# A vision transformer block with two sets of experts: held rows, routing in pieces, three weight sets

## The chip, the cores and the metric

The kernel runs on one core of a Trainium2 chip. The metric is the time of one execution on the device in microseconds (us); the number that counts is the median over runs. Engines are TensorE (PE in the rows; its weight loads are PEld), VectorE (DVE), ScalarE (ACT), GpSimd (POOL) and SyncE (SP, which only issues transfers). A "q" behind an engine's name is its instruction queue: issues of transfers, register work, semaphores. SBUF is the memory on the chip, PSUM the accumulators of TensorE.

## The reference, cut to what matters

64 images of 3x224x224 become 196 patches each, plus a class token: 197 tokens of 192 numbers. One attention layer with 12 heads follows, then a layer of experts:

```python
h = _L0_tok_ref(x, ...)                       # patches @ W, position, layer norm
h = h + _L0_attn_ref(_layernorm(h), ...)      # q, k, v, rotary, causal softmax, projection
h = h + _L0_ffn_ref(_layernorm(h), ...)
# inside _L0_ffn_ref, N = 64 * 197 tokens, EC = 4 common and 4 unique experts:
pc = softmax(h @ Wsc + bsc); pmax_c = max(pc); route_c = argmax(pc)
dropped = _drop_mask(route_c, pmax_c, capacity)   # not among the N/4 highest pmax of its expert
pu = softmax(h @ Wsu + bsu);                      route_u = argmax(pu)
out = common(h, route_c) + dropped * unique(h, route_u)
# each expert: gelu(x @ W1 + b1) @ W2 + b2, 192 -> 768 -> 192
```

Every token goes through one common expert. Those that exceed an expert's capacity also go through one unique expert. Which tokens are dropped is known only when all tokens are routed.

## The kernel before, in words

All products are done in fp32r, a format with fewer bits than float32. To keep float32's precision each operand is split into a high part (a cast) and a low part (value minus high part), and a product is three: high·high, high·low, low·high (`split3`, lines 174 to 176).

*Attention.* A loop of 64 images plus `LAST` = 7 steps. In step n each engine works on several images at different depths (`i(0)` is image n, `i(6)` is image n−6), and each engine runs its own list of calls in the order in which `step` of that engine writes it. Semaphores alone tie the engines. ScalarE casts patches (`patches_hi`, line 815), VectorE makes their low part, TensorE embeds; GpSimd computes reciprocal roots for three layer norms (`root`), applies the causal mask (`causal`) and, besides, the low parts of expert weights (`chunk_lo_part`). At `i(7)` TensorE computes an image's router logits.

*Routing.* The tokens of an expert must lie together, so each row of a token is scattered to its place in `sorted_rows` in HBM. The images are routed in `BATCHES`: seven of 8 images, then 4, 2, 2. `batch_softmax`, `batch_argmax` and `batch_places` of a batch stand in VectorE's step at two places, in three successive steps. Rows are stored to HBM (`store_rows`), completed there with probability and number (`store_meta`), loaded into one of three `stage` buffers (`load_stage`), and scattered by two indirect transfers from GpSimd (`sort_rows`, line 1353), one image a step, at the end of GpSimd's step. `turn_of[j]` is the step in which image j is scattered.

*Transition.* The last batches are routed, the remaining rows scattered, the ends of the lists are filled from `tail`, and a table of tiles is made (expert, first row and whether the weights are new, for each tile of 256 rows). All semaphores of the stage are then cleared.

*Common experts.* 53 tiles. In body k each engine works on tile k (loads), k−1 (transposition, cast and split), k−2 (first layer, gelu, split) and k−3 (second layer and result). ScalarE also issues the loads of weights and biases, which are conditional: each reads the table into registers, and the transfer happens only where the tile's flag says that two tiles ago another expert was in that buffer. Beside the tiles, VectorE finds each expert's threshold of `pmax` by 26 steps of bisection (a count over all tokens on VectorE, summed by TensorE, then `narrow`): four ahead of the loop, then two in each body, until `LATE` = 11. Twelve `late` steps follow, one in each body, which rank the dropped tokens; then GpSimd scatters their numbers to lists, four transfers in each body (`place_rows`).

*Unique experts.* 19 tiles of dropped tokens are gathered, computed alike, and added to the output.

The core of the second layer before, for columns `at` of expert weights with the two parts in `w2b[p][:, q, 0]` and `[:, q, 1]`:

```python
w = [w2b[p][:, q, a, at:at + C] for a in range(2)]
for i in range(2):
    s = slice(i * 128, (i + 1) * 128)
    mm = split3(pe, l2_bank[i], act_p[0][p][:, f, s], act_p[1][p][:, f, s], w[0], w[1],
                f == 0, f == FT - 1)
```

## Time and profile before

| | us |
|---|---|
| median of 3 runs (lowest to highest) | 2280.63 (2276.98 to 2286.22) |
| the profiled execution | 2288.61 |
| its span in the trace | 2286.9 |
| TensorE busy | 1828.2 (80%) |
| VectorE busy | 1532.7 (67%) |
| GpSimd busy | 1215.3 (53%) |
| ScalarE busy | 977.1 (43%) |
| attention, to the last image's logits | 0 to 1421 |
| transition | 1421 to 1475 |
| common experts | 1475 to 2063 |
| unique experts | 2077 to 2287 |

A busy share is a mean over stages with different limits, so the table alone names no bound. The span is the time between the first and the last instruction in the trace. Rows of the timeline give the start, the busy time, the engine and line, the operation, and in brackets how long the engine stood idle before it and what ended that.

### The profile page before, as it was taken

What the parts mean: (1) busy time and instruction counts of PE and PEld (TensorE: products, weight loads), DVE (VectorE), ACT (ScalarE), POOL (GpSimd) and SP (SyncE); (2) the same over time, 40 slices, a digit from 0 to 9 for tenths busy, and PEclk for the clock granted to TensorE, in tenths of its full rate; (3) what the DMA queues carried; (4) which work ended last, traced back from release to release, by engine and by line L of the source; (5) the groups of instructions that cost most, each with busy time, mean ns of one, the idle gap of its engine ahead of it and who ended that gap; (6) DMA issues with size and microseconds to landing.
All of it is one profiled execution on the core that took longest, in us unless ns stands there. A gap on an engine that the chain in (4) does not pass through costs nothing. (4 is left out here: it accounts for less than half of the span.)

```text
span 2286.9 us, 54320 instructions
## 1 busy us (share of the span) xinstructions
PE 1828.2 (80%) x18557; PEld 1643.3 (72%) x18557; DVE 1532.7 (67%) x3836; ACT 977.1 (43%) x2042; POOL 1215.3 (53%) x1593
## 2 busy tenths in 40 slices
PE   2799989989889889889898885056799889893886
PEld 2688868777777777777777764055798878883876
DVE  3578877777777777777777764265678556662564
ACT  2356656656556556556555542011232223231222
POOL 3456656767757767666667634201123656622553
PEclk9799989989989989989999975568899999996998
DMA  2446555656656656666666543531122542414542
GB/s 89 116 140 177 167 150 174 202 166 198 206 153 201 202 159 202 188 181 189 183 189 203 157 120 104 175 108 39 47 72 79 169 161 73 166 54 161 129 106 49
DMA packets 175345, 331.82 MB, mean 145 GB/s; under 512 B 53105, under 2 KB 120666, under 8 KB 175092
## 3 DMA queue, kind: packets, MB, share of 16 engines
q1 hardware_dynamic: 132372, 247.84, 37.0%
q0 software_dynamic: 25696, 40.79, 6.6%
q10 hardware_dynamic: 17024, 39.96, 5.1%
q8 instruction: 143, 2.34, 0.4%
q14 instruction: 110, 0.90, 0.1%
HBM read 374.57 MB, written 124.64 MB: 218 GB/s over the span
## 5 line engine op out<-in xcount | busy, mean ns | idle before, releaser
L1077 DVE TENSOR_REDUCE s_row_max<-psum 100x4 f32<-100x800 f32 (+2 forms) x320 | 282.7, 900 | 71.5 <-PE psum L653 70.1
L1561 POOL DMA_INDIRECT out_rows<-s_c_y,s_c_idx_out x106 | 104.3, 984 | 355.6 <-DVE s_c_y L1771 335.5
L897 ACT ACTIVATE s_p_k<-psum 100x800 f32<-100x800 f32 (+2 forms) x320 | 240.7, 777 | 83.6 <-PE psum L681 83.6
L1323 POOL TENSOR_SCALAR_AFFINE_SELECT s_p_k<-s_p_k 100x400 f32<-100x400 f32 (+2 forms) x320 | 193.9, 616 | 141.7 <-ACT s_p_k L897 141.6
L174 PE MATMUL psum<-s_w_hi,s_n1t_hi 128*100 128x384 f32 (+1 forms) x512 | 170.0, 332 | 104.1 <-DVE s_n1t_lo L1041 93.3
L174 PE MATMUL psum<-s_wemb_hi,s_x_hi 128*100 128x192 f32 x768 | 209.9, 273 | 37.5 <-DVE s_x_lo L972 34.4
L1288 POOL TENSOR_TENSOR s_rstd<-s_var_eps,s_minus_half 100x2 f32<-100x2 f32 x192 | 135.5, 706 | 188.9 <-DVE s_var_eps L1022 187.8
L1712 ACT CAST s_c_xt<-psum 128x512 fp32r<-128x512 f32 x53 | 31.1, 586 | 414.1 <-issue 274.6
L175 PE MATMUL psum<-s_wemb_lo,s_x_hi 128*100 128x192 f32 x768 | 204.2, 266 | 0.0
L176 PE MATMUL psum<-s_wemb_hi,s_x_lo 128*100 128x192 f32 x768 | 203.7, 265 | 0.0
L174 PE MATMUL psum<-s_c_w,s_c_act_hi 128*128 128x192 f32 x636 | 178.6, 281 | 21.2 <-DVE s_c_y L1771 21.2
L174 PEld LDWEIGHTS psum<-s_w_hi,s_n1t_hi 128*100 128x100 f32 x512 | 89.4, 175 | 124.8 <-DVE s_n1t_lo L1041 102.7
L175 PE MATMUL psum<-s_c_w,s_c_act_hi 128*128 128x192 f32 x636 | 176.3, 277 | 0.0
L176 PE MATMUL psum<-s_c_w,s_c_act_lo 128*128 128x192 f32 x636 | 176.0, 277 | 0.0
L174 PEld LDWEIGHTS psum<-s_wemb_hi,s_x_hi 128*100 128x100 f32 x768 | 137.7, 179 | 45.3 <-issue 32.2
L1313 POOL TENSOR_TENSOR s_qk_rot<-s_roped 100x192 f32<-100x192 f32 x256 | 162.6, 663 | 10.2 <-DVE s_roped L1053 10.2
L175 PE MATMUL psum<-s_w_lo,s_n1t_hi 128*100 128x384 f32 (+1 forms) x512 | 159.4, 311 | 0.0
L1353 POOL DMA_INDIRECT sorted_rows<-s_stage,s_pos_common x128 | 132.0, 1031 | 51.3 <-issue 33.1
L176 PE MATMUL psum<-s_w_hi,s_n1t_lo 128*100 128x384 f32 (+1 forms) x512 | 159.1, 311 | 0.0
L1053 DVE TENSOR_TENSOR s_roped<-psum,s_turns 100x768 f32<-100x768 f32 x128 | 122.5, 957 | 42.9 <-PE psum L176 38.3
L1723 ACT ACTIVATE s_c_act<-psum,s_c_b 128x256 f32<-128x256 f32 x318 | 124.2, 487 | 63.1 <-PE psum L1617 49.5
L174 PEld LDWEIGHTS psum<-s_c_w,s_c_act_hi 128*128 128x128 f32 x636 | 124.0, 195 | 27.0 <-DVE s_c_y L1771 27.0
(259 smaller groups left out, 6316.3 us busy)
## 6 DMA issues: line engine op xcount, KB each, us to landing
s_c_w<-w_parts ACTq DMA_DIRECT2D x53, 1536.0 KB
s_c_w<-w_parts ACTq DMA_DIRECT2D x53, 1152.0 KB
s_x_in<-in_x SPq DMA_DIRECT2D x64, 600.0 KB, 7.9
s_u_w<-w_parts ACTq DMA_DIRECT2D x19, 1536.0 KB
s_q_stack<-qk_dram SPq DMA_DIRECT2D x384, 75.0 KB
s_k_stack<-qk_dram SPq DMA_DIRECT2D x384, 75.0 KB
s_c_rows<-sorted_rows SPq DMA_DIRECT2D x53, 452.0 KB, 3.4
expert_in<-s_packed SPq DMA_DIRECT2D x64, 353.1 KB
```

The costliest lines, as they stand in the source:

```text
L174: eng.matmul(out, a_hi, b_hi, start=first, stop=False)
L175: eng.matmul(out, a_hi, b_lo, start=False, stop=False)
L176: return eng.matmul(out, a_lo, b_hi, start=False, stop=last)
L897: ins = act.activation(dst.rearrange("p (s a) q -> p a s q", a=2), t_banks[:, :, at0:at0 + (b - a) * n].rearrange("p a (s q) -> p a s q", ...
L1053: dve.tensor_tensor(roped[t][:].rearrange("p a (x n) -> p a x n", n=CH), src.unsqueeze(1).to_broadcast([T, 2, parts, CH]), turns_sb[:, t]. ...
L1077: ins = dve.tensor_reduce(rmax[at.u % 2][:, t, 0:HEADS].rearrange("p (a s) -> p a s", a=2)[:, :, a:b], s_banks[:, :, at0:at0 + (b - a) * n ...
L1288: pool.tensor_tensor(rstd[n][:], var_eps[n][:], half[:], ALU.pow).then_inc(root_done[n], 1)
L1313: ins = pool.tensor_tensor(dst[:, :, a], r[:, 0, :, a], r[:, 1, :, 1 - a], ALU.add)
L1323: ins = pool.affine_select(out=d, in_=d, compare_op=ALU.is_ge, fill=0.0, base=0, pattern=[[0, 2 * (b - a)], [1, T]], channel_multiplier=-1)
L1353: pool.indirect_dma_start(sorted_rows, bass.IndirectOffsetOnAxis(ap=plan["pos_c"][:, g:g + 1], axis=0), stage[j % STAGES][:, t, :], None, ...
L1561: pool.indirect_dma_start(out, bass.IndirectOffsetOnAxis(ap=idx_out[n % 2][:, i:i + 1], axis=0), y[n % 2][:, i, :], None, bounds_check=NRO ...
L1723: ins = act.activation(act_f[n % 2][:, f, :], l1_bank[k][:, i, :], ACT.Gelu, bias=b1b[n % 2][:, f:f + 1])
```

## The change

It has six parts, in three stages.

- *Rows held on the chip.* Ten buffers (`HELD`) hold the finished rows of ten images in SBUF. The scatter reads them there; stage buffers, their loads and the separate stores of probabilities and numbers go. GpSimd's two scatters of an image move to two places inside its step (`sort_turn`), and the numbers are written for each image. VectorE's `residual`, which fills a buffer, waits for the store and the scatter of the image ten before. To make room, patches and expert weights in attention get one buffer instead of two.
- *Routing in pieces.* Batches are of 4 images (then 2 and 2). Eight pieces stand in four successive steps, two in each, at two places of VectorE's step; the last two batches take a quicker table.
- *Weights.* In the common experts there are three sets of weights and biases (`SETS_C`), and the loads are issued by SyncE. A flag now looks three tiles back. The bias of the second layer is loaded twice, side by side.
- *Second layer.* In both expert stages high·high and high·low become one product over 384 adjacent columns, into two halves of a PSUM bank; low·high adds into the first half. VectorE then adds both halves.
- *Split of activations.* In the common experts the cast `act_hi` goes from VectorE to ScalarE, behind each pair of gelus.
- *Bisection.* The tests stand elsewhere in the body; the comparison is written expert by expert in bfloat16; the step size is a constant. Two `late` steps stand in each body, and the scatters of places are spread over the bodies that remain.

```diff
-BATCHES = [(8 * b, 8) for b in range(7)] + [(56, 4), (60, 2), (62, 2)]
+BATCHES = [(4 * b, 4) for b in range(15)] + [(60, 2), (62, 2)]
-STAGES = 3
+HELD = 10
...
+        held = buf("packed", [T, HELD, 2, ROW])
...
                 def residual(at):
-                    wait_dma(dve, rows_stored, at, 16, back=2)
+                    if at.n >= HELD:
+                        k = (at.n - HELD) // HELD + 1
+                        dve.wait_ge(rows_stored[at.n % HELD], 16 * k)
+                        dve.wait_ge(sorted_in[at.n % HELD], 32 * k)
...
+                SLOW = {(1, 0): (0,), (1, 1): (1,), (2, 0): (2,), (2, 1): (3,), (3, 0): (5,), (3, 1): (6,), (4, 0): (7,),
+                        (4, 1): (4,)}
+                FAST = {(1, 0): (0, 1, 2), (1, 1): (3, 4), (2, 1): (5, 6, 7)}
...
                     row_max(i(4), 2)
-                    batch_softmax(ending(s.n - LAST - 1))
                     stats2(i(1))
...
                     sum_rows(i(0), 0)
+                    pieces(s.n, 0)
+                    batch_logits(ending(s.n - LAST))
                     row_max(i(3), 0)
+                    pieces(s.n, 1)
                     sum_rows(i(0), 1)
                     stats1(i(0))
-                    batch_logits(ending(s.n - LAST))
-                    batch_argmax(ending(s.n - LAST - 1))
-                    batch_places(ending(s.n - LAST - 2))
...
                     root(i(1), 1, n1_done)
+                    sort_turn(s.n, 0)
                     causal(i(5), 1)
+                    number_rows(i(7))
                     root(i(6), 2, n2_done)
+                    sort_turn(s.n, 1)
                     chunk_lo_part(s)
                     causal(i(5), 2)
-                    number_rows(ending(s.n - LAST))
-                    for j in range(IMAGES):
-                        if turn_of[j] == s.n:
-                            sort_rows(j)
...
                 def body(k):
                     load_rows(tile(k))
+                    weights1(tile(k))
+                    weights2(tile(k - 1) if k > 2 else None)
...
-                            mm = split3(pe, l2_bank[i], act_p[0][p][:, f, s], act_p[1][p][:, f, s], w[0], w[1],
-                                        f == 0, f == FT - 1)
+                            pe.matmul(l2_bank[i], act_p[0][p][:, f, s], w, start=(f == 0), stop=False,
+                                      skip_group_check=True)
+                            mm = pe.matmul(l2_bank[i][:, 0, :], act_p[1][p][:, f, s], w[:, 0, :], start=False,
+                                           stop=(f == FT - 1), skip_group_check=True)
...
+                        act.wait_ge(gelu, 3 * n + k + 1)
+                        act.copy(act_p[0][n % 2][:, f, :], act_f[n % 2][:, f, :]).then_inc(ahi, 1)
...
-                    for i in range(2):
-                        ins = dve.tensor_tensor(ysum[:, i, :], l2_bank[i], b2b[p][:], ALU.add)
+                    dve.tensor_tensor(ysum[:], l2_banks[:, :, 1, :], b2b[n % SETS_C][:], ALU.add).then_inc(b2_added, 1)
+                    dve.wait_ge(b2_added, n + 1)
+                    ins = dve.tensor_tensor(ysum[:], l2_banks[:, :, 0, :], ysum[:], ALU.add)
...
                 def body(k):
+                    test(k, 1, narrow)
                     x_lo(tile(k - 1))
-                    count_above(EARLY + 2 * k)
+                    test(k, 0, count_above)
+                    late(2 * (k - LATE))
                     parts(tile(k - 2), 0)
-                    narrow(EARLY + 2 * k)
                     parts(tile(k - 2), 1)
-                    count_above(EARLY + 2 * k + 1)
                     parts(tile(k - 2), 2)
+                    test(k, 0, narrow)
+                    late(2 * (k - LATE) + 1)
                     result(tile(k - 3))
-                    narrow(EARLY + 2 * k + 1)
-                    late(k - LATE)
+                    test(k + 1, 1, count_above)
```

GpSimd in one step of attention in which an image is sorted, before; `s_rstd` and `s_shift` come from `root`, the digit behind them says of which norm, `AFFINE_SELECT` is the causal mask:

```order
L1288 TENSOR_TENSOR s_rstd1<-s_var_eps1,s_minus_half 100x2
L1290 TENSOR_TENSOR s_shift1<-s_neg_mean1,s_rstd1 100x2
L1323 AFFINE_SELECT s_p_k1_1<-s_p_k1_1 100x200
L1323 AFFINE_SELECT s_p_k0_1<-s_p_k0_1 100x4x100
L1288 TENSOR_TENSOR s_rstd2<-s_var_eps2,s_minus_half 100x2
L1290 TENSOR_TENSOR s_shift2<-s_neg_mean2,s_rstd2 100x2
L1333 TENSOR_TENSOR s_w_part1<-s_w_raw1,s_w_part1 128x384
L1323 AFFINE_SELECT s_p_k0_1<-s_p_k0_1 100x4x100
L1353 DMA sorted_rows<-s_stage1,s_pos_common 52480x452 x2
L1288 TENSOR_TENSOR s_rstd0<-s_var_eps0,s_minus_half 100x2
L1290 TENSOR_TENSOR s_shift0<-s_neg_mean0,s_rstd0 100x2
L1323 AFFINE_SELECT s_p_k0_1<-s_p_k0_1 100x4x100
```

The same of the change:

```order
L1274 TENSOR_TENSOR s_rstd1<-s_var_eps1,s_minus_half 100x2
L1276 TENSOR_TENSOR s_shift1<-s_neg_mean1,s_rstd1 100x2
L1335 DMA sorted_rows<-s_packed,s_pos_common 52480x452
L1309 AFFINE_SELECT s_p_k1_0<-s_p_k1_0 100x200
L1309 AFFINE_SELECT s_p_k0_0<-s_p_k0_0 100x4x100
L1326 TENSOR_SCALAR s_packed<-s_numbers 100x2
L1274 TENSOR_TENSOR s_rstd2<-s_var_eps2,s_minus_half 100x2
L1276 TENSOR_TENSOR s_shift2<-s_neg_mean2,s_rstd2 100x2
L1335 DMA sorted_rows<-s_packed,s_pos_common 52480x452
L1318 TENSOR_TENSOR s_w_part<-s_w_raw,s_w_part 128x384
L1309 AFFINE_SELECT s_p_k0_0<-s_p_k0_0 100x4x100
L1274 TENSOR_TENSOR s_rstd0<-s_var_eps0,s_minus_half 100x2
```

The pair of scatters (`x2`, reading `s_stage1`) in front of `s_rstd0` has become two single ones, one behind `s_shift1` and one behind `s_shift2`, reading `s_packed`; the numbering (`s_numbers`) has come in.

VectorE before, in a step that computes a batch's softmax (`s_total` to `s_meta0`), behind the third row maximum:

```order
L972 TENSOR_TENSOR s_x_lo<-s_x_in1,s_x_hi 128x1200
L1077 TENSOR_REDUCE s_row_max1<-psum 100x2x2
L1159 TENSOR_REDUCE s_total<-s_prob 100x32
L1160 RECIPROCAL s_total<-s_total 100x32
L1161 TENSOR_TENSOR s_prob<-s_prob,s_total 100x128
L1162 TENSOR_REDUCE s_pmax<-s_prob 100x32
L1163 RECIPROCAL s_total<-s_pmax 100x32
L1166 TENSOR_TENSOR s_meta0<-s_pmax,s_total 100x16x2
L1014 BN_STATS s_stat1<-s_h_new2 100x6 x2
L1018 BN_AGGR s_mv1<-s_stat1 100x2 x2
L1021 TENSOR_SCALAR s_neg_mean1<-s_mv1 100x2
```

VectorE of the change, in a step with the first two pieces, around the row maximum of `i(3)` (100x2x5):

```order
L991 TENSOR_TENSOR s_xs<-psum,s_tok_table 100x192
L1145 TENSOR_REDUCE s_total<-s_prob 100x16
L1146 RECIPROCAL s_total<-s_total 100x16
L1147 TENSOR_TENSOR s_prob<-s_prob,s_total 100x64
L1059 TENSOR_REDUCE s_row_max0<-psum 100x2x5
L1149 TENSOR_REDUCE s_pmax<-s_prob 100x16
L1150 RECIPROCAL s_total<-s_pmax 100x16
L1152 TENSOR_TENSOR s_packed<-s_pmax,s_total 100x8x2
L991 TENSOR_TENSOR s_xs<-psum,s_tok_table 100x192
L996 BN_STATS s_stat0<-s_xs 100x6 x2
```

The six softmax instructions, on half as many columns, now stand in two groups of three behind the first and ahead of the second `s_xs` (`sum_rows`).

ScalarE in one body of the common experts, before, from the loads of biases to the gelus (`TENSOR_LOAD` reads the table into a register):

```order
L1702 ISA
L1702 DMA s_c_b10<-in_b1 128x6
L1704 ISA
L1704 DMA s_c_b20<-in_b2 128x192
L1675 TENSOR_LOAD s_tables
L1675 ISA x2
L1675 TENSOR_LOAD s_tables
L1675 ISA x2
L1683 ISA
L1683 DMA s_c_w11<-w_parts 128x4x768
L1712 CAST s_c_xt1<-psum 128x512
L1723 ACTIVATE s_c_act0<-psum,s_c_b10 128x256 x6
```

The same stage of the change, one body:

```order
L1716 CAST s_c_xt0<-psum 128x512
L1727 ACTIVATE s_c_act1<-psum,s_c_b12 128x256 x2
L1734 CAST s_c_act_hi1<-s_c_act1 128x512
L1727 ACTIVATE s_c_act1<-psum,s_c_b12 128x256 x2
L1734 CAST s_c_act_hi1<-s_c_act1 128x512
L1727 ACTIVATE s_c_act1<-psum,s_c_b12 128x256 x2
L1734 CAST s_c_act_hi1<-s_c_act1 128x512
L1716 CAST s_c_xt1<-psum 128x512
```

Loads and table reads are gone from ScalarE; a cast stands behind each pair of gelus.

## Rows read from the trace of the kernel before

**Rows 1.** One line, cast of an image's patches: min/median/max ns, first and last start.

```profile
L815 ACT CAST s_x_hi<-s_x_in x49: 1173/1177/1188, 289.9 to 1284.8; 128x1200 fp32r<-128x1200 f32 x49
```

**Rows 2.** Table of windows: length, busy us of each engine, granted clock, DMA share, GB/s.

```profile
198.90:271.70 72.80, 69.22 (x850) 60.16 (x849) 61.05 (x145) 48.73 (x98) 49.65 (x72) 1.00 0.62 174
459.18:461.44 2.26, 1.65 (x20) 1.17 (x18) 2.09 (x7) 0.73 (x2) 2.26 (x6) 1.00 0.92 323
1547.10:1646.50 99.40, 66.85 (x454) 65.82 (x455) 60.62 (x150) 18.01 (x42) 11.68 (x13) 0.81 0.13 41
1676.50:1746.20 69.70, 67.95 (x585) 66.55 (x585) 56.87 (x134) 22.25 (x56) 16.79 (x17) 1.00 0.24 79
2142.90:2226.80 83.90, 71.39 (x598) 68.74 (x597) 52.48 (x144) 25.08 (x64) 48.95 (x36) 0.97 0.44 90
```

**Rows 3.** Waits of ScalarE, windows 198.90:271.70 and 525.30:621.50: total us, times, longest.

```profile
ACT s_xn L828 <- POOL s_shift L1290: 2.7, 4, 0.7
...
ACT s_xn L828 <- POOL s_shift L1290: 13.4, 5, 2.9
```

**Rows 4.** Timeline of GpSimd, plain and sorting step: start, us, operation, idle before.

```profile
244.84 0.85 POOL L1323 TENSOR_SCALAR_AFFINE_SELECT s_p_k<-s_p_k 100x200 f32<-100x200 f32 x2 [1.38 <-ACT s_p_k L897]
...
249.36 1.00 POOL L1333 TENSOR_TENSOR s_w_part<-s_w_raw,s_w_part 128x384 fp32r<-128x384 f32 x1 [1.45 <-ACT s_w_part L919]
...
522.24 0.99 POOL L1353 DMA_INDIRECT sorted_rows<-s_stage,s_pos_common  x1 [0.30 <-issue]
523.27 0.72 POOL L1288 TENSOR_TENSOR s_rstd<-s_var_eps,s_minus_half 100x2 f32<-100x2 f32 x1
```

**Rows 5.** Timeline of VectorE in a plain step, and TensorE behind a batch.

```profile
263.19 0.56 DVE L1106 TENSOR_TENSOR s_packed<-psum,s_h_new 100x384 f32<-100x384 f32 x1 [0.37 <-PE psum L176]
...
266.00 1.20 DVE L1077 TENSOR_REDUCE s_row_max<-psum 100x10 f32<-100x1000 f32 x1 [0.78 <-PE psum L653]
268.01 0.36 DVE L1009 TENSOR_TENSOR s_xs<-psum,s_tok_table 100x192 f32<-100x192 f32 x1 [0.82 <-PE psum L176]
...
463.55 0.52 PE L585 MATMUL psum<-s_identity,s_att 100*96 100x100 f32 x4 [2.72 <-DVE s_att L1090]
```

**Rows 6.** Timeline of VectorE, GpSimd and SyncE in the transition.

```profile
1428.35 0.16 DVE L1218 TENSOR_TENSOR s_pos_common<-s_place,s_hole 100x4 uint32<-100x4 f32 x1
...
1458.67 0.99 POOL L1353 DMA_INDIRECT sorted_rows<-s_stage,s_pos_common  x1 [0.30 <-issue]
...
1454.05 6.16 SPq L553 DMA_DIRECT2D sorted_rows<-s_tail  x4
```

**Rows 7.** One line, first cast of a common tile, in two stretches.

```profile
L1712 ACT CAST s_c_xt<-psum x10: 585/585/586, 1500.3 to 1646.5; 128x512 fp32r<-128x512 f32 x10
...
L1712 ACT CAST s_c_xt<-psum x43: 585/586/588, 1646.5 to 2043.2; 128x512 fp32r<-128x512 f32 x43
```

**Rows 8.** Waits of TensorE, window 1547.10:1646.50.

```profile
PE psum L1643 <- DVE s_c_cnt L1792: 34.9, 6, 6.0
```

**Rows 9.** One line, first cast of a unique tile.

```profile
L2121 ACT CAST s_u_xt<-psum x19: 585/586/587, 2087.7 to 2267.4; 128x512 fp32r<-128x512 f32 x19
```

**Rows 10.** Page, part 6: DMA issues, KB each, us to landing.

```profile
s_x_in<-in_x SPq DMA_DIRECT2D x64, 600.0 KB, 7.9
```

**Rows 11.** Timeline of TensorE: products of 384 columns, then of 192.

```profile
253.23 0.33 PE L175 MATMUL psum<-s_w_lo,s_n1t_hi 128*100 128x384 f32 x1
253.40 0.34 PE L176 MATMUL psum<-s_w_hi,s_n1t_lo 128*100 128x384 f32 x1
...
1702.29 0.28 PE L174 MATMUL psum<-s_c_w,s_c_act_hi 128*128 128x192 f32 x1
...
1702.62 0.28 PE L174 MATMUL psum<-s_c_w,s_c_act_hi 128*128 128x192 f32 x1
```

**Rows 12.** Groups of VectorE by line, window 1676.50:1746.20: busy us, mean ns, idle before.

```profile
L1755 DVE TENSOR_TENSOR s_c_act_lo<-s_c_act,s_c_act_hi 128x512 fp32r<-128x512 f32 x24 | 16.6, 692 | 0.8
L1753 DVE CAST s_c_act_hi<-s_c_act 128x512 fp32r<-128x512 f32 x24 | 10.1, 422 | 0.2
```

More of the change, by code:

```diff
@@ L219, in attention @@
         used = []
-        sorted_in = [sem(f"sorted_in{i}") for i in range(STAGES)]
+        sorted_in = [sem(f"sorted_in{i}") for i in range(HELD)]
         def sem(name):
@@ L277, in attention @@
         att_t = [buf(f"att_t_{a}", [128, 2, ROWS], F32R) for a in ("hi", "lo")]
-        packed = [buf(f"packed{i}", [T, 2, ROW]) for i in range(2)]
+        held = buf("packed", [T, HELD, 2, ROW])
+        packed = [held[:, i] for i in range(HELD)]
         n2 = [r[:, :, 0:C] for r in packed]
@@ L377, in batch_of, with fast, ready_step @@
             return next(b for b, (f, c) in enumerate(BATCHES) if f <= n < f + c)
+        def fast(b):
+            return sum(BATCHES[b]) - 1 >= FAST_FROM
+        def ready_step(b):
+            return sum(BATCHES[b]) - 1 + LAST + (2 if fast(b) else 4)
         turn_of = []
@@ L760, in router @@
                     bank_over(pe, at, "N2T")
[L761 removed]
+                    for b in range(len(BATCHES)):
+                        if prefix_step(b) == at.n + LAST:
+                            prefix(b)
                     for t in range(2):
@@ L805, in _ @@
                 pe.wait_ge(o_read, len(O_USES) * IMAGES)
-                prefix(len(BATCHES) - 1)
+                for b in range(len(BATCHES)):
+                    if prefix_step(b) >= IMAGES + LAST:
+                        prefix(b)
             @block.scalar
@@ new lines, in _, with pieces @@
+                PIECES = 8
+                SLOW = {(1, 0): (0,), (1, 1): (1,), (2, 0): (2,), (2, 1): (3,), (3, 0): (5,), (3, 1): (6,), (4, 0): (7,),
+                        (4, 1): (4,)}
+                FAST = {(1, 0): (0, 1, 2), (1, 1): (3, 4), (2, 1): (5, 6, 7)}
+                def pieces(n, slot):
+                    for b in range(len(BATCHES)):
+                        after = n - (sum(BATCHES[b]) - 1 + LAST)
+                        for piece in (FAST if fast(b) else SLOW).get((after, slot), ()):
+                            batch_piece(b, piece)
@@ L1358, in step, with sort_turn @@
+                def sort_turn(n, t):
+                    for j in range(IMAGES):
+                        if turn_of[j] == n:
+                            sort_rows(j, t)
                 def step(s):
@@ L1643, in count, with test @@
                     pe.matmul(bank_cnt, ones16[:], cnt16[:], start=True, stop=True).then_inc(summed, 1)
+                def test(k, half):
+                    i = EARLY + 2 * k - half
+                    if EARLY <= i < BISECT:
+                        count(i)
                 def prefix(n):
```

526 lines of the change are left out of this document (250 added, 276 removed).

## The prediction

> **What bounds the kernel now.** I first cut the span at the starts of recurring instructions: the cast of an image's patches (`x_hi`, once per attention step), and the first cast of a tile in each expert stage. Then I read, for each stretch, who waits.
>
> *Attention.* From image 15 to image 63 there are 49 casts, so 48 steps in 994.9 us, 20.73 us each [rows 1]. The window 198.90:271.70 holds four steps before any batch has been routed: 18.2 us each, TensorE busy 69.22 of 72.80 us at full clock [rows 2]. So the loop without routing is bound by TensorE, and what exceeds 18.2 us comes from routing and sorting. Two things do it. (a) In the window 525.30:621.50, where each step sorts an image but no batch is computed, a step takes 96.2 / 5 = 19.2 us, and ScalarE waits 13.4 us in 5 steps for GpSimd's `shift`, against 2.7 in 4 steps of the plain window [rows 3]. GpSimd's timeline shows why: two scatters stand at its step's end, and the root that follows starts right behind them, at 523.27, with no idle time, while elsewhere in the step GpSimd idles 1.38 and 1.45 us [rows 4]. (b) A batch of 8 images puts six softmax instructions, 2.26 us, at one place of VectorE's step (459.18 to 461.44, in the table of windows, [rows 2]); behind them the normalisation starts late, and TensorE stands 2.72 us for `att` [rows 5].
>
> *Transition.* The last place of a row is computed at 1428.5, but the last scatter starts at 1458.67: each image is first stored, loaded back into one of three stages, then scattered; the tails of the lists are issued behind that, 1454.05 to 1460.2 [rows 6].
>
> *Common experts.* Nine tiles from 1500.3 to 1646.5 take 16.2 us each, 42 from there to 2043.2 take 396.7 us, 9.45 each [rows 7]. In the first stretch two tests of the bisection stand in each tile; TensorE waits 34.9 us in 6 tiles for VectorE's count [rows 8], and its mean clock is 0.81 [rows 2]. In the quiet stretch 1676.50:1746.20 a tile takes 69.7 / 8 = 8.71 us with TensorE busy 67.95 of 69.70 us: bound by TensorE. During the later tiles VectorE's copies run beside GpSimd's scatters of places and the tile takes over 9.
>
> *Unique experts.* 18 intervals from 2087.7 to 2267.4 are 9.98 us each [rows 9]; TensorE is busy 71.39 of 83.90 us, clock 0.97 [rows 2].
>
> **The change part by part.**
>
> *Sort in two halves, from rows held in SBUF.* The scatters move to GpSimd's idle times after the second and third root. A scatter is 0.99 us and 0.30 us of issue [rows 4], 1.3 against idle times of 1.38 and 1.45: hidden, and the root behind the old place starts on time. If the cover were gone, the step stays at 19.2. Numbering moves from once a batch to each image, a tiny operation in GpSimd's remaining idle time. VectorE's residual now waits for the scatter of the image ten before, which is issued in the step before; behind the residual stand `sum_rows` and the rest of VectorE's step, and TensorE waits for those. Most of a step lies between the two, so I count it at nothing; each us that a scatter took beyond that would be a us per step. SyncE loses 64 loads of stages and ten stores of metadata, and stores an image's rows only once they are complete. The patches get one buffer, so their load is issued after `x_lo` and no longer a step ahead; it lands in 7.9 us [rows 10] of the 16 that are left.
>
> *Routing in pieces.* A batch of 4 is spread over four steps, two pieces a step, at two places where VectorE waits for TensorE, 0.78 and 0.82 us [rows 5]. The old softmax in two halves is 2.26 / 2 = 1.1 us a slot at the most (batches are half as wide; for so small tiles much of an instruction's time may be fixed). A slot is then between 0 and 0.35 us late, a step 18.2 to 18.9; I take 18.5, nearer to the idle times, since the operands are half as large. Attention: 48 × (20.73 − 18.5) = **−107** (−121 to −88).
>
> *Transition.* After the last place only the scatters of the last two images (four, 1.3 us apart) and a short backlog remain: with four left the last one starts 4 us after 1428.5, with the ten of the last five images 12 us after, instead of 30. I take 6, since the older ones run while the last places are computed. The tails no longer stand behind stage loads. **−24** (−18 to −26).
>
> *Layer 2 of the experts with 384 columns.* Per tile 36 products of 192 columns become 12 of 384 and 12 of 192. Three products of 192 columns take 0.33 us from start to start (1702.29 to 1702.62), 0.11 each; attention's products with 384 columns start 0.17 apart [rows 11]. So 36 × 0.11 = 4.0 against 12 × (0.17 + 0.11) = 3.4: −0.6 us a tile. By the Trainium skill ("TensorE: Matmul & The Clock Gate", Back-to-back issue gap), sustained spacing is 81 ns at 128 columns and 131 ns at 512; an estimate on the line between them is 89 ns for 192 and 114 ns for 384, which would make 3.2 into 2.4 and save 0.8 us a tile. The trace disagrees with both figures, 0.11 and 0.17, so the sum goes by the rows.
>
> *Splits and loads move.* The three copies that make `act_hi`, 0.42 us each on VectorE, go to ScalarE, where a cast of that size takes 0.586 [rows 7, 12]. ScalarE loses all table loads and conditional issues of weights, so its first cast of a tile no longer stands behind `ydone` and the bias loads. These go to SyncE with a third set of buffers: per tile four table loads and five conditional transfers, beside the load of rows with one more table load. Four tail writes, each with a table load, took 6.16 us on SyncE while scatters ran [rows 6], 1.5 us for a pair; at that rate five are 7.5 us a tile, just hidden below the 7.7 of the tile (below), and two or three tiles ahead of it. VectorE's result becomes two adds of 128x384; the nearest row is 0.56 us for 100x384 [rows 5], so +0.5 us there against −1.27 for the copies.
>
> Steady tile: 8.71 − 0.6 = 8.1 if nothing else goes; if every one of its remaining 34 products (turns and layer 1) started 0.11 apart, 3.7 + 3.4 = 7.1. I take 7.7 for 35 tiles. Seven tiles hold the folding steps, now two per tile; for them I keep 9.3, today's level. 42 tiles: 65 + 270 = 335 instead of 396.7, **−62** (−40 to −80).
>
> *Bisection tiles.* Counts and replies are put so that layer 1 runs between them. What stays serial is layer 1 and turns (3.7), layer 2 (3.4), then VectorE's result (two adds and the product, 2.1) and a count (a compare and a reduction over 100x512; the nearest row, 128x512, is 0.69 [rows 12], so 1.4): 10.6 us at full clock. TensorE still stands 3.5 us in each tile, and with 5.8 us of standing these tiles now show a clock of 0.81. Between 10.6 and today's 16.2 I take the middle, 13.4: 9 × (16.2 − 13.4) = **−25** (−50 to 0).
>
> *Unique experts.* They keep two buffers and their loads on ScalarE; layer 2 is shortened, but the interval is one chain from `y` through issues, cast, split, activations and result, with TensorE idle 12.5 of 83.9 us. Only the result lengthens, by one 128x384 add: 18 × 0.56 = **+10** (0 to +10).
>
> *Sum.* −107 − 24 − 62 − 25 + 10 = −208 against the profiled execution's 2288.6: 2080.6. That execution stands 8 us over the median 2280.6, so **2073 us**.
>
> **The rivals.**
> - *The slots are late (14%).* Pieces and scatters fill idle times to within 0.1 us; a piece that delays `row_max` or `sum_rows` delays TensorE at once, since that is what VectorE waits for and hands on. Against it: the batch's halves are half as wide as the row that I priced them by. Steps stay at 19.2: 48 × 0.7 = +34, 2107 us.
> - *The common tiles stay a cycle (10%).* If a tile is bound by cast, split, activations, result as unique tiles are, the shorter layer 2 gives nothing: 8.7 instead of 7.7 for 35 tiles, +35, and bisection tiles stay at 16.2, +25: 2133 us. Against it: 67.95 of 69.70 busy.
> - *Unique tiles fall to half clock (4%).* With 0.6 us less work and 0.6 more wait, TensorE idles about 2.5 us of 9.98 a tile; if the clock falls, its 7.9 us of work doubles and the tile takes some 14: +4 × 18 = +75, 2148 us.
> - *SyncE becomes the bound, slower than before (4%).* All loads of a tile now stand in one queue in order, and one that waits for its buffer holds the rows of the next tile. It decides from (335 + 208) / 42 = 12.9 us a tile, 2.6 us for each table load with its transfers; at 13.2 a tile the time would be some 2292 us. Against it: the row gives 1.5, with the transfers and beside scatters.
> - *Better than forecast (8%).* 18.2 us steps, 7.3 us tiles: about 2035.
>
> **How the numbers follow.** The forecast's own chance is 60%, its range from its terms' bounds about 2035 to 2120. The range 2030 to 2150 takes in all cases but SyncE's, and leaves 15% for its edges. About 0.5% is what a measurement of this kernel can tell from no change, 11 us; only SyncE's case ends outside faster, at or beyond the time of before: faster 0.95, same 0.01, slower 0.04.
>
> **What the profile after would show.** Casts of patches 18.2 to 18.9 us apart with no steps of 22 to 24; GpSimd's root not directly behind a scatter; ScalarE's wait for `shift` near 0.7 a step. Casts of common tiles 7.7 apart in the quiet stretch, 13 to 14 in the bisection. The last scatter some 6 us behind the last place. Unique casts 0.5 us farther apart. The prediction is wrong if steps stay above 19, if common tiles stay above 8.5, or if TensorE there waits for weights or rows.

## The result and the profile after

The changed kernel takes 2155.01 us (median of 4 runs, 2151.72 to 2165.63), against 2280.12 us before: a ratio of 0.946, 95% interval 0.942 to 0.950. The profiled execution has a span of 2154.4 us, against 2286.9.

The casts that cut the stages, of the changed kernel (of patches in attention; of the common tiles two to eleven; of tile eleven and the 42 behind it; of the unique tiles), answer to [rows 1, 7, 9]:

```profile
L798 ACT CAST s_x_hi<-s_x_in x49: 1175/1179/1184, 293.2 to 1235.1; 128x1200 fp32r<-128x1200 f32 x49
...
L1716 ACT CAST s_c_xt<-psum x10: 578/586/586, 1424.8 to 1550.8; 128x512 fp32r<-128x512 f32 x10
...
L1716 ACT CAST s_c_xt<-psum x43: 578/586/590, 1550.8 to 1904.4; 128x512 fp32r<-128x512 f32 x43
...
L2133 ACT CAST s_u_xt<-psum x19: 585/586/588, 1952.1 to 2134.1; 128x512 fp32r<-128x512 f32 x19
```

Attention takes 941.9 us for 48 steps, 19.62 us each. Nine tiles with bisection take 126.0 us, 14.0 each; the 42 intervals behind them 353.6 us; 18 unique intervals 182.0 us, 10.11 each. Between the last cast of patches and the second common tile there are 189.7 us, before 215.5.

Four windows of the changed kernel, columns as in [rows 2]: attention; a stretch at the start of one step; a quiet stretch of common tiles; a change of expert:

```profile
293.20:1235.10 941.90, 860.36 (x10202) 741.44 (x10201) 826.30 (x2068) 585.78 (x1165) 718.69 (x1008) 0.96 0.63 179
349.90:353.40 3.50, 3.50 (x32) 2.46 (x34) 2.36 (x4) 1.67 (x3) 2.75 (x4) 0.52 0.72 205
1642.90:1672.80 29.90, 29.90 (x234) 29.90 (x234) 19.00 (x41) 19.09 (x41) 19.80 (x21) 1.00 0.30 90
1672.80:1716.80 44.00, 39.49 (x292) 38.85 (x291) 23.58 (x51) 23.58 (x51) 22.47 (x23) 0.96 0.80 277
```

In the quiet stretch four tiles take 29.9 us, 7.47 each, with TensorE busy all the time at full clock, against 8.71 a tile before. Attention's mean clock is 0.96, and the second row is a stretch in which it is 0.52. In the last row transfers are busy 80% of the time and four casts in a row span 29.1 us instead of 22.4.

The stages beside the terms of the prediction, from the two profiled executions:

| stretch | before, us | after, us | change | predicted |
|---|---|---|---|---|
| 48 steps of attention | 994.9 | 941.9 | −53.0 | −107 |
| last patches to second common tile | 215.5 | 189.7 | −25.8 | −24 |
| nine bisection tiles | 146.2 | 126.0 | −20.2 | −25 |
| 42 other common intervals | 396.7 | 353.6 | −43.1 | −62 |
| 18 unique intervals | 179.7 | 182.0 | +2.3 | +10 |
| the rest of the span | 353.9 | 361.2 | +7.3 | 0 |
| span | 2286.9 | 2154.4 | −132.5 | −208 |

### The profile page after: what moved, and what is told of

Same layout as the page of the kernel before. It is cut to its first block and busy times, and to the rows that moved or that the text cites. A ratio compares the mean times of both kernels' runs of the same rounds, so it can differ in the third digit from the quotient of the medians.

```text
span 2154.4 us, 52647 instructions
## 1 busy us (share of the span) xinstructions
PE 1769.2 (82%) x17731; PEld 1589.9 (74%) x17731; DVE 1592.7 (74%) x3866; ACT 1090.0 (51%) x2208; POOL 1271.9 (59%) x1653
## 5 line engine op out<-in xcount | busy, mean ns | idle before, releaser
L1593 POOL DMA_INDIRECT out_rows<-s_c_y,s_c_idx_out x106 | 113.3, 1069 | 290.4 <-DVE s_c_y L1776 267.1
L1727 ACT ACTIVATE s_c_act<-psum,s_c_b 128x256 f32<-128x256 f32 x318 | 132.8, 468 | 134.3 <-PE psum L1649 94.1
L1665 PE MATMUL psum<-s_c_w,s_c_act_hi 128*128 128x384 f32 x636 | 188.4, 364 | 7.9 <-DVE s_c_y L1776 7.7
L1759 DVE TENSOR_TENSOR s_c_act_lo<-s_c_act,s_c_act_hi 128x512 fp32r<-128x512 f32 x159 | 108.9, 691 | 115.2 <-ACT s_c_act_hi L1734 110.7
L1335 POOL DMA_INDIRECT sorted_rows<-s_packed,s_pos_common x128 | 136.7, 1068 | 79.1 <-issue 78.8
L1299 POOL TENSOR_TENSOR s_qk_rot<-s_roped 100x192 f32<-100x192 f32 x256 | 177.4, 722 | 2.8 <-DVE s_roped L1035 2.8
L1667 PE MATMUL psum<-s_c_w,s_c_act_lo 128*128 128x192 f32 x636 | 160.1, 252 | 0.0
L1288 POOL TENSOR_TENSOR s_h_new<-s_h_new,s_beta 100x384 f32<-100x384 f32 x64 | 137.5, 2148 | 5.0
L176 PEld LDWEIGHTS psum<-s_wemb_lo,s_x_hi 128*100 128x100 f32 x768 | 134.5, 175 | 0.0
```

What stands on the lines that cost most here:

```text
L176: eng.matmul(out, a_hi, b_lo, start=False, stop=False)
L1288: pool.tensor_tensor(h, h, b, ALU.add).then_inc(h_done, 1)
L1299: ins = pool.tensor_tensor(dst[:, :, a], r[:, 0, :, a], r[:, 1, :, 1 - a], ALU.add)
L1335: pool.indirect_dma_start(sorted_rows, bass.IndirectOffsetOnAxis(ap=plan["pos_c"][:, g:g + 1], axis=0), packed[j % HELD][:, t, :], None, b ...
L1665: pe.matmul(l2_bank[i], act_p[0][p][:, f, s], w, start=(f == 0), stop=False, skip_group_check=True)
L1667: mm = pe.matmul(l2_bank[i][:, 0, :], act_p[1][p][:, f, s], w[:, 0, :], start=False, stop=(f == FT - 1), skip_group_check=True)
```

## The experiments

All start from the changed kernel (2155 us). A step or tile is the time between two casts as above. The kernel before was run beside each group of experiments; its medians range from 2274 to 2280 us. So two times that lie less than some 6 us apart don't tell two kernels apart; there the stretches of the profiled executions are given. Attention varies, too, where no edit touches it: in the five kernels that leave it as it is in the changed one, its 48 steps take from 938.8 to 955.5 us.

**Two instructions moved to the next slot.** In every batch one instruction in each of two pieces is stretched. All of these two lines in the changed kernel (min/median/max ns):

```profile
L1152 DVE TENSOR_TENSOR s_packed<-s_pmax,s_total x15: 153/1729/1739, 307.5 to 1171.2; 100x16 f32<-100x16 f32 x9, 100x8 f32<-100x8 f32 x6
...
L1195 DVE TENSOR_TENSOR s_ahead<-s_ahead,s_mask x12: 192/1700/1716, 345.0 to 1210.3; 100x32 f32<-100x32 f32 x12
```

Such an operation takes 0.15 to 0.2 us where it isn't stretched; 22 of these 27 take 1.3 us or more. One such place in VectorE's timeline, then GpSimd's, then TensorE's (start, us, idle before):

```profile
344.74 0.19 DVE L1194 TENSOR_TENSOR s_ahead<-s_ahead,s_base 100x32 f32<-100x32 f32 x1
344.97 1.69 DVE L1195 TENSOR_TENSOR s_ahead<-s_ahead,s_mask 100x32 f32<-100x32 f32 x1
...
348.17 0.56 DVE L1023 TENSOR_TENSOR s_n1t_lo<-psum,s_n1t_hi 96x400 fp32r<-96x400 f32 x1
...
343.99 1.09 POOL L1335 DMA_INDIRECT sorted_rows<-s_packed,s_pos_common  x1 [0.58 <-issue]
345.11 1.01 POOL L1318 TENSOR_TENSOR s_w_part<-s_w_raw,s_w_part 128x384 fp32r<-128x384 f32 x1
346.07 0.54 POOL L1309 TENSOR_SCALAR_AFFINE_SELECT s_p_k<-s_p_k 100x400 f32<-100x400 f32 x1
...
348.79 0.42 PE L175 MATMUL psum<-s_w_hi,s_n1t_hi 128*100 128x384 f32 x1 [2.36 <-DVE s_n1t_lo L1023]
```

The instruction that reads `s_ahead` and the mask starts at 344.97, as GpSimd turns from its scatter to the low part of an expert chunk, and ends at 346.66, when GpSimd's low part and the mask operation behind it are over (346.61). Its neighbour at 344.74, which ran beside the scatter, took 0.19. `s_n1t_lo` is then late and TensorE stands 2.36 us. Both instructions stand third in the pieces of slot 1; the edit puts them at the start of slot 0 of the next step:

```diff
                         link(dve.reciprocal(each(total, n), each(pmax, n)))
+                    if piece == 8:
                         for at, k, c in runs_of(b):
...
+                    if piece == 9:
                         link(dve.tensor_tensor(a, a, mask16[:, 0:n, :], ALU.mult))
...
-                SLOW = {... (2, 0): (2,), ... (4, 0): (7,),
+                SLOW = {... (2, 0): (8, 2), ... (4, 0): (9, 7),
```

> Two instructions of VectorE, the product that fills s_packed and the product of s_ahead with the mask, move from the second slot of their step to the first slot of the next step; nothing else changes. Theory P: each of them starts just as GpSimd begins the low part of a chunk of expert weights, stands some 1.5 us instead of 0.2, makes s_n1t_lo late, TensorE stands 2.3 us and then runs at half clock into the next step. Then the stretches of 1.7 us go, steps of attention fall from 19.6 to 18.2 to 18.6 us, TensorE shows no low clock between images 16 and 63, and the time falls from 2155 to 2085 to 2105 us. Rival Q: VectorE's steps are simply too full with pieces; moving 0.2 us of work from one slot to another then gives under 0.4 us a step, and the time stays at 2135 us or more.

Measured: 2093.28 us, ratio to before 0.920 (0.916 to 0.924). Casts of patches, the moved instruction, and the window of attention of this kernel:

```profile
L798 ACT CAST s_x_hi<-s_x_in x49: 1177/1179/1186, 288.8 to 1166.6; 128x1200 fp32r<-128x1200 f32 x49
...
L1197 DVE TENSOR_TENSOR s_ahead<-s_ahead,s_mask x12: 179/181/182, 355.3 to 1160.1; 100x32 f32<-100x32 f32 x12
...
288.80:1166.60 877.80, 830.78 (x10202) 721.71 (x10201) 787.12 (x2068) 585.91 (x1165) 715.43 (x1008) 1.00 0.67 192
```

A step takes 877.8 / 48 = 18.29 us, the moved instruction 0.18, and the clock is 1.00 throughout. That is theory P's number; the same work of VectorE is still done, so rival Q falls. TensorE's wait for `s_n1t_lo` in the 48 steps (us in total, times, longest), in the changed kernel and in this one:

```profile
PE psum L175 <- DVE s_n1t_lo L1023: 78.0, 48, 2.6
```

```profile
PE psum L175 <- DVE s_n1t_lo L1023: 47.0, 48, 2.2
```

The wait is 31.0 us shorter, of 64 us that attention gained.

**GpSimd's low part made small.**

```diff
-                    pool.tensor_tensor(w_part[:, 1, :], w_raw[:], w_part[:, 0, :].bitcast(F32), ALU.subtract)\
+                    pool.tensor_tensor(w_part[:, 1, 0:2], w_raw[:, 0:2], w_part[:, 0, 0:2].bitcast(F32), ALU.subtract)\
```

> GpSimd's low part of each chunk of expert weights is computed for 2 of 384 columns only (the others stay zero, so the experts' low weight parts are left out); pieces and scatters stay where they are in the changed kernel. Theory P (the low part of the chunk, 1.0 us, holds VectorE up): the stretched instructions fall from 1.7 to under 0.9 us, steps fall to 18.2 to 18.9 us, the time to 2085 to 2120 us. Rival R (the scatter that stands directly ahead of it on GpSimd holds VectorE up): the two instructions still take over 1.2 us, steps stay above 19.2 us, the time above 2140 us.

Measured: 2113.63 us, ratio 0.929 (0.924 to 0.934), steps of 18.75 us. The same place, VectorE and GpSimd:

```profile
341.63 0.19 DVE L1194 TENSOR_TENSOR s_ahead<-s_ahead,s_base 100x32 f32<-100x32 f32 x1
341.86 0.90 DVE L1195 TENSOR_TENSOR s_ahead<-s_ahead,s_mask 100x32 f32<-100x32 f32 x1
...
340.88 1.09 POOL L1336 DMA_INDIRECT sorted_rows<-s_packed,s_pos_common  x1 [0.58 <-issue]
342.01 0.20 POOL L1319 TENSOR_TENSOR s_w_part<-s_w_raw,s_w_part 128x2 fp32r<-128x2 f32 x1
342.15 0.54 POOL L1310 TENSOR_SCALAR_AFFINE_SELECT s_p_k<-s_p_k 100x400 f32<-100x400 f32 x1
```

With a low part of 0.20 us the instruction takes 0.90 us, the bound that theory P had set, not 1.70, and again ends with the mask operation (342.69). So rival R falls: the scatter, which is as long as before, doesn't explain the 1.70. What fits both kernels is the low part together with the mask operation that follows it without a gap; the mask operation alone was not tried. The 0.9 that is left is more than theory P explains, since it named the low part alone.

**Scatters back at the step's end** (on top of the moved instructions):

```diff
-                    sort_turn(s.n, 0)
...
-                    sort_turn(s.n, 1)
                     chunk_lo_part(s)
                     causal(i(5), 2)
+                    sort_turn(s.n, 0)
+                    sort_turn(s.n, 1)
```

> The version with the two instructions moved (2093 us), with GpSimd's two scatters of an image back at the end of its step. The prediction's cause (a): the root behind them is late, ScalarE waits for shift some 2.7 us a step, and a step goes from 18.2 to about 19.2 us: 2093 becomes 2130 to 2145 us. Rival Y: the scatters' place was never the cause, the pieces alone gave the gain: steps stay below 18.6, 2093 to 2105 us.

Measured: 2144.0 us, 0.941 (0.939 to 0.943), steps of 19.35 us on average, 928.7 us for the 48. ScalarE's wait for `shift` in five steps of this kernel:

```profile
ACT s_h_new L811 <- POOL s_shift L1278: 13.2, 5, 2.7
```

and in five steps with the scatters inside the step:

```profile
ACT s_h_new L811 <- POOL s_shift L1278: 3.4, 5, 0.8
```

This is the 13.4 of [rows 3] again. Moving the scatters alone is worth 51 us, in the whole and in the 48 steps (928.7 against 877.8), and the prediction's cause (a) is shown. Its cause (b), the batch at one place, was not tried by itself: from the 994.9 us of before to 928.7 there are 66 us for it and for all else that changed in attention.

**Two sets of weights instead of three.**

```diff
-SETS_C = 3
+SETS_C = 2
```

> The common experts have two sets of weights and biases instead of three (the table's flag looks two tiles back); the loads stay on SyncE. Theory S: a change of expert costs 7 to 9 us because three sets, 8 MB, stand in one queue ahead of biases and rows; with 5.3 MB the three changes of expert cost 3 to 6 us each, the first tiles start earlier, steady tiles stay at 7.5 us: the time falls by 10 to 25 us, to 2130 to 2145. Rival T: the third set is what keeps the steady tile at 7.5, since SyncE must otherwise wait for a buffer with the next rows behind it: steady tiles rise above 7.8 us and the time stays or rises, 2150 to 2185 us.

Measured: 2192.37 us, 0.963 (0.959 to 0.967): 37 us slower than with three sets, so theory S fell here and rival T held, by more than it had forecast (2185). Of that, 30.6 us lie in the 42 intervals of the common tiles (384.2 against 353.6); attention, which this edit doesn't touch, was 13.6 longer in the profiled execution. Steady tiles take 7.4 to 8.9 us. In a window of six ordinary tiles of this kernel ScalarE waits for biases in each, and TensorE for rows:

```profile
ACT s_c_act L1727 <- DMA s_c_b<-in_b: 15.2, 6, 2.7
...
PE psum L1629 <- DMA s_c_rows<-sorted_rows: 3.2, 6, 1.3
```

**Biases a body earlier**, as a function of their own that loads the table's entry once more, called for tile k in body k:

```diff
+                def biases(n):
+                    e, new, p = entry(n, 1, ALL_E - 1), entry(n, 2, 1) > 0, n % SETS_C
                     since(sp, ydone, n - SETS_C + 1)
...
                         weights2(k)
+                    biases(tile(k))
```

> Three sets, but the biases of a tile are loaded one body earlier, ahead of its second-layer weights and of the next tile's first-layer weights (two more table loads a tile on SyncE). Theory S: ScalarE's waits for biases at the three changes of expert (8.0, 8.6 and 10.6 us) fall below 3 us, and the time falls by 10 to 20 us, to 2135 to 2145. Rival U: the weights and rows behind them are then waited for instead, and the time falls by less than 6 us.

Measured: 2165.76 us, 0.951 (0.946 to 0.955), 11 us more than the changed kernel; in the profiled execution the 42 intervals grew by 6.8 us and attention, which this edit doesn't touch, by 8.9. The waits for biases are gone, but at the changes of expert TensorE now waits 5 to 6 us for rows, and some ordinary tiles rise to 8 to 9 us. SyncE now waits for an earlier tile's result ahead of the biases (19.2 us in 11 waits, between 1590 and 1690 us), and the next tile's rows stand behind that. Rival U held.

**Rows on ScalarE's queue and biases early** (on top of the moved instructions); `biases` takes the entry that `weights1` loaded, and `load_rows` now waits and issues on ScalarE:

```diff
                 def body(k):
-                    load_rows(tile(k))
                     weights1(tile(k))
...
+                    biases(tile(k))
...
                 def body(k):
+                    load_rows(tile(k))
                     x_hi(tile(k - 1))
```

> The version with the two instructions moved (2093 us), with the loads of a tile's rows issued by ScalarE, so that they no longer stand behind the weights in SyncE's queue, and with biases loaded one body earlier without more table loads. Theory S: rows and biases behind the weights in one queue are what a change of expert costs; the waits for both fall below 2 us, the three changes cost 2 to 4 us each instead of 7 to 9, and the time falls to 2072 to 2085 us. Rival W: the 8 MB of three sets keep all transfers busy whichever queue they are in; waits for weights or rows of the same size take their place, and the time stays at 2088 us or more.

Measured: 2090.93 us, 0.919 (0.917 to 0.921), no gain that can be told from 2093.28. Rows are still waited for: ScalarE itself now stands (6.6 us at one change) before it issues them, at the same wait for a free row buffer. By the letter rival W holds, but the next run shows that its reason, the limit of the transfers, is wrong.

**Six row buffers** (on top of the moved instructions). At a change of expert of the changed kernel SyncE issues, start and us:

```profile
1674.15 0.40 SPq L1545 DMA_DIRECT2D s_c_w<-w_parts  x1
...
1676.93 0.25 SPq L1562 DMA_DIRECT2D s_c_b<-in_b  x2
1682.56 0.35 SPq L1526 DMA_DIRECT2D s_c_rows<-sorted_rows  x1
1684.40 0.39 SPq L1545 DMA_DIRECT2D s_c_w<-w_parts  x1
```

Behind the biases at 1676.93 nothing is issued for over 5 us, since `load_rows` waits until the output of five tiles back has left its buffer, and the second set's weights (1684.40) stand behind it. SyncE's waits of this kind from 1670 to 1717 us (line 1525 is that wait):

```profile
SPq L1525 <- DMA out_rows<-s_c_y,s_c_idx_out: 14.7, 4, 5.6
```

```diff
-DEEP = 5
+DEEP = 6
```

> The version with the two instructions moved (2093 us) with six buffers for a tile's rows instead of five, so that SyncE issues a tile's rows, and the weights behind them, without waiting for the scatter of the output five tiles back. Theory S2: at a change of expert SyncE stands at that wait between the first and the second set's loads, with the transfers idle meanwhile; without it the second set starts some 5 us earlier, each change of expert costs 3 to 5 us less, and the time falls to 2078 to 2086 us. Rival W: 8 MB in three tiles are the limit in themselves, the time stays at 2089 us or more.

Measured: 2074.84 us, 0.912 (0.907 to 0.917): 18 us less than with the moved instructions alone. Four casts at the change of expert, and SyncE's issues, of this kernel:

```profile
L1718 ACT CAST s_c_xt<-psum x4: 580/583/586, 1625.1 to 1649.4; 128x512 fp32r<-128x512 f32 x4
...
1612.31 0.24 SPq L1564 DMA_DIRECT2D s_c_b<-in_b  x2
1613.34 0.35 SPq L1528 DMA_DIRECT2D s_c_rows<-sorted_rows  x1
1615.17 0.39 SPq L1547 DMA_DIRECT2D s_c_w<-w_parts  x1
```

and the same four casts of the changed kernel:

```profile
L1716 ACT CAST s_c_xt<-psum x4: 580/584/586, 1687.7 to 1716.8; 128x512 fp32r<-128x512 f32 x4
```

24.3 us instead of 29.1; rows are issued 0.8 us behind the biases, and TensorE's wait for rows is gone there. SyncE's wait for outputs is gone too; it waits for results ahead of the biases instead (10.4 us in six), and ScalarE's waits for biases remain (7.6 us in two). Theory S2 held, by a little more than forecast, and rival W fell: the same 8 MB were loaded. The 42 intervals take 336.0 us.

**The common experts' second layer as it was**, with one add in the result:

```diff
-                            pe.matmul(l2_bank[i], act_p[0][p][:, f, s], w, start=(f == 0), stop=False,
-                                      skip_group_check=True)
-                            mm = pe.matmul(l2_bank[i][:, 0, :], act_p[1][p][:, f, s], w[:, 0, :], start=False,
-                                           stop=(f == FT - 1), skip_group_check=True)
+                            mm = split3(pe, l2_bank[i][:, 0, :], act_p[0][p][:, f, s], act_p[1][p][:, f, s],
+                                        w[:, 0, :], w[:, 1, :], f == 0, f == FT - 1)
```

> The changed kernel with the common experts' second layer as it was: three products of 192 columns, one bank half, one add of 128x384 for the result. The prediction's term: 0.6 us a tile of TensorE, so a steady tile goes from 7.5 to 8.0 or 8.1 us and the time from 2155 to 2175 to 2190 us. Rival V (a tile is bound by the cycle of cast, split and result, and VectorE's shorter result gives back what TensorE loses): the tile stays below 7.7 and the time below 2163 us.

Measured: 2166.99 us, 0.951 (0.948 to 0.954). The steady tile goes from 7.5 to 8.0 us, as the prediction's term had it, so rival V falls for the steady tile. But the whole rises by 12 us only, and the 42 intervals by 7.0, less than expected: two tiles behind the bisection that take 11.7 and 12.3 us in the changed kernel take 9.1 and 8.4 here. Why they do was not tried.

**The unique experts' second layer as it was**: the same edit on this stage's `l2_bank[n]`, and its result without the second add:

```diff
-                        ins = dve.tensor_tensor(ysum[:, n, :], l2_bank[n][:, 1, :], b2b[p][:], ALU.add)
+                        ins = dve.tensor_tensor(ysum[:, n, :], l2_bank[n][:, 0, :], b2b[p][:], ALU.add)
...
-                    dve.tensor_tensor(ysum[:], l2_banks[:, :, 0, :], ysum[:], ALU.add).then_inc(ysummed, 1)
```

> The changed kernel with the unique experts' second layer as it was. The prediction's term: only the longer result counts in the unique tiles' chain, 0.56 us each, so undoing it takes the interval from 10.1 to 9.5 us and saves 8 to 10 us, to 2145 us. Rival X: the products of layer 2 stand in the chain as well, their 0.6 us offset the longer result, and the time changes by less than 4 us.

Measured: 2145.1 us, 0.943 (0.939 to 0.946): 10 us less, but the two ranges of the ratio overlap. In the profiled executions the 18 intervals take 175.7 us instead of 182.0, 9.76 each instead of 10.11; in the two other pairs of kernels that differ by this edit alone they fall by 4.9 and 6.9. So the wide second layer with its longer result costs 5 to 7 us in this stage, less than the term's 10 and more than the 4 below which rival X would have held. Most quiet intervals fall by the 0.6 us of the term; those at a change of expert vary from run to run.

**Two and three corrections together.** The moved instructions with the unique experts' old second layer:

> The version with the two instructions moved, and the unique experts' second layer as it was before the change. The two gains lie in different stages, so they add: 2093 less 10 is 2083 us (2079 to 2087). If they did not add, 2090 or more.

Measured: 2083.52 us, 0.916 (0.911 to 0.921), 10 us less than with the moved instructions alone. These two and the six row buffers:

> All three corrections together: the two instructions moved, six row buffers in the common experts, the unique experts' second layer as before the change. They act in attention, common and unique experts, so they add: 2155 less 62, less 18, less 10 is 2065 us (2060 to 2070).

Measured: 2067.39 us, 0.907 (0.903 to 0.910). The corrections add, within 3 us of what was expected. This version beats the changed kernel by 88 us and the one before by 213.

## Why the prediction was wrong

It forecast 2073 us, 2030 to 2150, and the time is 2155: faster, as forecast, but by 125 us instead of 208. Of the some 75 us that separate the two sums in the table, 54 lie in attention and 19 in the 42 intervals.

*The step that failed: "A slot is then between 0 and 0.35 us late, a step 18.2 to 18.9; I take 18.5".* The pieces were priced by what each instruction takes alone, and by that price they fit: with two instructions moved, the step is 18.29. The step left out what GpSimd does at the same moment. At slot 1 the third instruction of two of the eight pieces meets GpSimd's low part and the mask operation, and stands 1.5 us longer, 22 times; in two more steps another VectorE instruction close to it does (at 659.64 and 1212.01 us). That is 24 × 1.5 = 36 us on VectorE, and TensorE's wait for `s_n1t_lo` shows 31 of them, of the 64 us between 941.9 and 877.8. For the remaining 33 there is TensorE's clock, whose mean of 0.96 over 941.9 us leaves room for that: 0.04 × 941.9 = 38 us. In the step of the timeline above, the products of 384 columns go from 0.17 to 0.32 us apart within 1.5 us of the wait of 2.36:

```profile
349.40 0.34 PE L175 MATMUL psum<-s_w_hi,s_n1t_hi 128*100 128x384 f32 x1
349.58 0.34 PE L176 MATMUL psum<-s_w_lo,s_n1t_hi 128*100 128x384 f32 x1
...
350.16 0.53 PE L176 MATMUL psum<-s_w_lo,s_n1t_hi 128*100 128x384 f32 x1
350.48 0.53 PE L177 MATMUL psum<-s_w_hi,s_n1t_lo 128*100 128x384 f32 x1
```

and the stretch 349.90 to 353.40 has a granted clock of 0.52, that is mostly the lower level of 1.2 GHz. The step after it takes 19.8 us without any stretched instruction in it. With the waits gone (first experiment) the clock is 1.00 and both kinds of slow step are gone but for one of 19.8 us. So a wait of 1.5 us on VectorE cost about 64 / 24 = 2.7 us.

The rival "the slots are late", 2107 us at 14%, named the place, but its mechanism was too much work in a slot; the steps of 19.2 that it named were 19.62 by another one. The rivals whose numbers lie nearer to 2155, 2133 and 2148 us, are nearer by chance: neither of their mechanisms came.

That VectorE and GpSimd hold each other up could have been read in the profile of before. GpSimd's timeline there, two steps, and VectorE's `x_lo` in both:

```profile
504.51 1.01 POOL L1302 TENSOR_TENSOR s_h_new<-s_xn,s_beta 100x384 f32<-100x384 f32 x1
...
526.52 2.23 POOL L1302 TENSOR_TENSOR s_h_new<-s_xn,s_beta 100x384 f32<-100x384 f32 x1
...
506.69 1.40 DVE L972 TENSOR_TENSOR s_x_lo<-s_x_in,s_x_hi 128x1200 fp32r<-128x1200 f32 x1
...
526.47 1.41 DVE L972 TENSOR_TENSOR s_x_lo<-s_x_in,s_x_hi 128x1200 fp32r<-128x1200 f32 x1 [1.41 <-ACT s_x_hi L815]
```

GpSimd's addition of 100x384 takes 1.01 us when `x_lo` begins behind it, and 2.23 us when it starts just after `x_lo`, whose two operands lie in SBUF: it ends 0.87 us after `x_lo`. The Trainium skill has the rule ("SBUF — State Buffer", Who interferes with whom): a VectorE instruction with two inputs in SBUF contends with a GpSimd instruction that reads SBUF, and whoever comes second is blocked for the whole of the other. The traces agree that they contend, and these rows, with GpSimd as the second, fit the order as well. For the stretched instructions of VectorE the order isn't shown: their rows start 0.14 to 0.25 us ahead of GpSimd's low part (344.97 and 345.11 above), and yet it is VectorE that stands. An instruction with one operand in PSUM isn't held up, in two rows of the changed kernel:

```profile
350.12 0.96 DVE L1035 TENSOR_TENSOR s_roped<-psum,s_turns 100x768 f32<-100x768 f32 x1 [0.22 <-PE psum L177]
...
350.57 1.01 POOL L1286 TENSOR_TENSOR s_h_new<-s_h_new,s_gamma 100x384 f32<-100x384 f32 x1 [0.67 <-ACT s_h_new L811]
```

`s_roped` runs to 351.08 and GpSimd's multiplication from 350.57, each in its usual time. The traces go further than the rule in one point: VectorE's instruction stood until two GpSimd instructions in a row (1.01 and 0.54) were over, not one. Nor are two operands in SBUF needed. In the kernel with the moved instructions the one slow step that is left has an operation with a single tile as input, which takes 0.17 us elsewhere, VectorE's row and then GpSimd's:

```profile
1144.89 1.38 DVE L1003 TENSOR_SCALAR s_neg_mean<-s_mv 100x2 f32<-100x2 f32 x1
...
1145.23 1.00 POOL L1320 TENSOR_TENSOR s_w_part<-s_w_raw,s_w_part 128x384 fp32r<-128x384 f32 x1
```

*The second step: loads "just hidden below the 7.7 of the tile (below), and two or three tiles ahead of it".* In the steady tile this held: 7.47. It did not at a change of expert, where SyncE was not ahead. Waits at one of the three, from the changed kernel:

```profile
ACT s_c_act L1727 <- DMA s_c_b<-in_b: 8.0, 1, 8.0
PE psum L1629 <- DMA s_c_rows<-sorted_rows: 2.8, 1, 2.8
```

Three sets of 2.7 MB are loaded there in one queue, in which rows and biases stand behind weights, and SyncE stood at the wait for a free row buffer. The three changes take 29.1, 29.3 and 31.2 us for three tiles each; with six buffers 24.3, 23.7 and 24.1. That is 17.5 us, against the 19 by which the 42 intervals missed their term. The fourth rival named this queue ("one that waits for its buffer holds the rows of the next tile"), but priced it only as a bound for every tile.

*What held.* Of its own signs of being wrong two came, steps above 19 and TensorE waiting for rows, and one did not, common tiles above 8.5. Cause (a), the scatters' place, is worth 51 us (2144.0 against 2093.3, with the scatters back at the step's end). The transition gave −25.8 for −24; its last scatter starts 9 us behind the wait for the last place, not 6:

```profile
1366.06 0.99 POOL L1335 DMA_INDIRECT sorted_rows<-s_packed,s_pos_common  x1 [0.30 <-DVE s_pos_common L1198]
...
1375.11 0.99 POOL L1335 DMA_INDIRECT sorted_rows<-s_packed,s_pos_common  x1 [0.31 <-issue]
```

Bisection tiles gave −20.2 for −25, 14.0 us each for 13.4. The second layer's 0.6 us a steady tile measured 0.5, and the steady tile 7.47 instead of 7.7. The longer result in the unique tiles costs 5 to 7 us where its term was 10, and their intervals grew by 2.3 us in all: the three longest, 43.8 us before, took 39.8 after, for a reason that was not sought. The second rival, a common tile that stays a cycle, fell with the 7.47; the third, half clock in the unique tiles, did not come, for a tile there takes 10.11 us and not 14.

*The sums.* Three figures of the prediction don't follow from its own terms. Its bounds, added straight, give 2004 to 2145 us and not 2035 to 2120; 2155 lies outside both. "Better than forecast" with 18.2 us steps and 7.3 us tiles is 2073 − 14 − 14 = 2045, not 2035. And a tile of 14 us has no room for the 7.9 us of work doubled, which is 15.8. None of them decides the outcome. That the kernel with all three corrections takes 2067 us is close to the forecast of 2073, but the terms that missed elsewhere stay in it, so the nearness is partly luck.

## What to carry to other kernels

Work that fits a gap by its duration must also fit by its operands: ask which other engine reads the same memory in that moment, and look for instructions of one shape whose durations differ within a trace. A wait on the engine that feeds TensorE costs more than its length when TensorE's clock falls behind it (here 2.7 us for 1.5), and part of the loss appears in the next step, which looks innocent. Moving loads to an idle queue also moves them behind each other's waits; a prefetch is as deep as the scarcest buffer in the queue, here the rows.

## What the runs showed of the hardware that was not expected

A VectorE instruction of 0.2 us took 1.70 beside two GpSimd instructions of 1.01 and 0.54, and 0.90 when the first of them was 0.20, though by its row it had started ahead of both. A wait of TensorE of 2.36 us was followed by products at 0.32 instead of 0.17 us apart; behind waits of 1.5 us in the kernel with the small low part, some steps (18.2 us) show no such stretch and some (19.8 us) do.
